# Differential attention at the head of a decoder: the key product two units behind the query product, the first value product behind the scores, two loads counted by themselves

**Profile.** How to read it: one execution, slowest core, us unless ns; L and a number is a source line. 1 busy time by engine, 2 the same in 40 slices (tenths; PEclk the granted TensorE clock), 3 DMA queues, 4 the chain that set the end, 5 groups by cost and what they waited for, 6 DMA issues and landing times.

```text
span 1406.3 us, 20724 instructions
## 1 busy us (share of the span) xinstructions
PE 1282.9 (91%) x7490; PEld 879.7 (63%) x7490; DVE 863.1 (61%) x1780; ACT 738.8 (53%) x1908; POOL 262.5 (19%) x286
## 2 busy tenths in 40 slices
PE   5988999899999999899999998999999998899853
PEld 3656666456565658677777777886566565556431
DVE  3787776565857653466546466515665775876744
ACT  3878786675767562111111122233877676786731
POOL 3332332000100000502000012202121222322222
PEclk8999997999999999999999999999999999999995
DMA  6012000200000000111113003020000000000000
GB/s 241 1 69 84 37 1 24 118 1 1 1 1 1 1 1 0 42 40 59 41 40 145 1 1 150 0 97 39 1 1 1 1 1 1 1 9 0 9 1 15
DMA packets 11906, 44.94 MB, mean 32 GB/s; under 512 B 4496, under 2 KB 7312, under 8 KB 9376
## 3 DMA queue, kind: packets, MB, share of 16 engines
q1 hardware_dynamic: 10368, 41.39, 7.9%
q0 software_dynamic: 1008, 2.17, 0.6%
q10 hardware_dynamic: 432, 0.07, 0.0%
HBM read 42.58 MB, written 1.05 MB: 31 GB/s over the span
## 4 chain that ended last, share of the span: by engine, by line
PE 72%; DVE 11%; ACT 9%; issue 6%; POOL 2%; DMA 0%; POOLq 0%; ACTq 0%; DVEq 0%
PE banks L1573 34%; PE banks L1752 8%; PE banks L1740 8%; PE banks L1731 7%; PE banks L1861 4%; ACT work L925 2%; PE banks L1625 2%; PE banks L1864 1%; ACT work L884 1%; DVE x_nm L1202 1%; DVE a_nm L1166 1%; ACT work L1067 1%; POOL work L821 1%; DVE work L1186 1%; PE banks L1837 1%
## 5 line engine op out<-in xcount | busy, mean ns | idle before, releaser
L933 ACT ACTIVATE work<-banks 128x512 f32<-128x512 f32 x256 | 140.0, 594 | 129.9 <-PE banks L1740 129.0
L925 ACT ACTIVATE work<-banks,x_nm 128x512 f32<-128x512 f32 x256 | 174.0, 692 | 39.5 <-DVE x_nm L1202 39.3
L1202 DVE TENSOR_REDUCE x_nm<-banks 128x2 f32<-128x1024 f32 x128 | 156.1, 1220 | 52.2 <-PE banks L1731 51.2
L1740 PEld LDWEIGHTS banks<-ident,work 128*128 128x128 f32 x1024 | 109.2, 141 | 120.7 <-issue 86.1
L1740 PE MATMUL banks<-ident,work 128*128 128x128 f32 x1024 | 143.2, 281 | 22.3 <-ACT work L915 10.4
L1573 PE MATMUL banks<-XT,fold 128*128 128x256 f32 x608 | 151.8, 386 | 1.7 <-ACT work L915 1.0
L1731 PE MATMUL banks<-side,work 64*128 64x512 f32 x512 | 144.5, 639 | 2.1 <-ACT work L925 1.1
L1752 PE MATMUL banks<-work,kvr 128*64 128x256 f32 x1024 | 127.8, 393 | 1.4 <-DVE work L1511 0.7
L884 ACT ACTIVATE work<-banks,a_nm 128x256 f32<-128x256 f32 x256 | 118.6, 487 | 16.4 <-DVE a_nm L1166 13.9
L1573 PEld LDWEIGHTS banks<-XT,fold 128*128 128x128 f32 x608 | 107.9, 190 | 27.3 <-issue 13.2
L839 POOL TENSOR_TENSOR work<-work 128x512 f32<-128x512 f32 x64 | 68.3, 1068 | 281.7 <-DVE work L1398 281.7
(11 more groups left out here) (221 smaller groups left out, 2191.2 us busy)
## 6 DMA issues: line engine op xcount, KB each, us to landing
staged<-in_chunks SPq DMA_DIRECT2D x8, 2304.0 KB, 9.1
staged<-in_m_experts SPq DMA_DIRECT2D x8, 1344.0 KB, 5.8
work<-in_d_w SPq DMA_DIRECT2D x2, 1024.0 KB, 11.4
X<-in_x SPq DMA_DIRECT2D x4, 256.0 KB, 4.5
work<-in_d_win SPq DMA_DIRECT2D x1, 1024.0 KB, 8.0
out_x<-X SPq DMA_DIRECT2D x4, 256.0 KB, 2.1
work<-in_a_wq SPq DMA_DIRECT2D x1, 512.0 KB, 4.1
work<-in_a_wk SPq DMA_DIRECT2D x1, 512.0 KB, 6.5
```

The costliest lines, as they stand in the source:

```text
L925: ins = act.activation(x_P[:, i % 3, a, :], view(scores, 2, LC)[:, a, :], ACT.Exp, bias=x_nm[:, i % 4, a:a + 1], accum_out=x_rs[:, i % 4, ...
L933: free(act.activation(turned(i, a), view(e, LT, P), ACT.Copy), e)
L1202: dve.tensor_reduce(x_nm[:, i % 4, :], view(e, 2, LC), AX.X, ALU.max, negate=True)\
L1740: ins = pe.transpose(view(e, LT, P)[:, k], x_P[:, i % 3, a, k * P:(k + 1) * P], ident[:, :])
```

**Timings so far.**

| | before |
|---|---|
| median of 3 runs | 1407.44 us (1407.09 to 1409.71) |
| the profiled execution | 1408.34 us, span in the profile 1406.3 us |
| TensorE busy over the span | 1282.9 us, 91% |
| VectorE, ScalarE, GpSimd busy | 61%, 53%, 19% |
| TensorE busy in 60 to 100, 100 to 140, 140 to 180, 180 to 220 us | 34.80, 36.68, 36.29, 35.17 of 40 us |
| identity, from issue to landing | 2.9 us (issued at 0.73) |
| lambda, from issue to landing | 6.7 us (issued at 1.73) |

**Computes.**

```python
n = layernorm(x)
q1, k1, q2, k2, v = (n @ w.T for w in (q1_w, k1_w, q2_w, k2_w, v_w))   # in heads
a = softmax(q1 @ k1.T / 4) - lam[h] * softmax(q2 @ k2.T / 4)
x = x + (a @ v) @ o_w.T
# then cross attention, experts, a gated convolution with an MLP, cross attention, a quantised MLP
```

**Change tried.** In the list of steps, the key product of the next four units moves from the unit after the query product to the second unit after it. The value product of the first batch moves from ahead of the first scores to behind the scores of the second unit. The first key product takes a buffer of the ring TURN in place of QUERIES. The identity and the key weights get a semaphore each: the first transpose waits for the identity alone, and the first key product for its weights alone; the value and output weights are waited for at the first value product.

```diff
@@ schedule() @@
     add("a_q", 0)
     add("a_k", 0)
-    add("a_v", 0)
     for i in range(n + 6):
...
-        if i < n and i % 4 < 2 and i // 4 + 1 < n // 4:
-            add(("a_q", "a_k")[i % 4], i // 4 + 1)
+        if i < n and i % 2 == 0 and i // 4 + 1 < n // 4:
+            add(("a_q", "a_k")[i % 4 // 2], i // 4 + 1)
+        if i == 1:
+            add("a_v", 0)
@@ decoder() @@
             ring = RINGS.get(e[0], TURN) if attention else ANY
+            if e == ("a_k", 0):
+                ring = TURN
@@ loads @@
-            sp.dma_start(a_wk, d["a_wk"]).then_inc(a_weights, 16)
+            sp.dma_start(a_wk, d["a_wk"]).then_inc(ak_weights, 16)
             sp.dma_start(a_wv, d["a_wv"]).then_inc(a_weights, 16)
...
-            act.dma_start(ident[:, :], d["ident"]).then_inc(consts_loaded, 16)
+            act.dma_start(ident[:, :], d["ident"]).then_inc(ident_loaded, 16)
             act.dma_start(qmask[:, :], d["qmask"]).then_inc(consts_loaded, 16)
@@ TensorE: xt, a_in, a_v @@
                 if xt_no[(kind, b)] == 0:
-                    pe.wait_ge(consts_loaded, 48)
+                    pe.wait_ge(ident_loaded, 16)
...
-                        pe.wait_ge(*((aq_weights, 16) if e[0] == "a_q" else (a_weights, 48)))
+                        pe.wait_ge(*((aq_weights, 16) if e[0] == "a_q" else (ak_weights, 16)))
...
             def a_v(e):
                 b = e[1]
+                if b == 0:
+                    pe.wait_ge(a_weights, 32)
```

More of the change, by code:

```diff
@@ L554, in decoder @@
         consts_loaded = sem("consts_loaded")
+        ident_loaded = sem("ident_loaded")
         a_weights = sem("a_weights")
+        ak_weights = sem("ak_weights")
         half_set = sem("half_set")
@@ L860, in a_q @@
                 if e[1] == 0:
-                    act.wait_ge(consts_loaded, 48)
+                    act.wait_ge(consts_loaded, 32)
                 for m in range(2):
@@ L1173, in a_inverse @@
                 if i == 0:
-                    dve.wait_ge(consts_loaded, 48)
+                    dve.wait_ge(consts_loaded, 32)
                     link(dve.tensor_scalar(neg_lambda[:, :], neg_lambda[:, :], -1.0, None, ALU.mult))
@@ L1417, in w_table @@
             def w_table(e):
+                dve.wait_ge(ident_loaded, 16)
                 dve.wait_ge(w_indices, 80)
```

**Effect.** Run time went down by 1.3%.

| | before | after |
|---|---|---|
| median | 1408.58 us (1407.09 to 1411.28, 4 runs) | 1390.47 us (1388.43 to 1391.30, 4 runs) |
| ratio | | 0.9866, 95% interval 0.9849 to 0.9883 |
| the profiled execution, its span | 1408.34, 1406.3 us | 1390.50, 1388.7 us |
| TensorE busy | 1282.9 us | 1279.4 us |
| mean granted clock | 0.972 | 0.975 |

The kernel became 18 us faster, and the predicted range (1389 to 1402) holds the time. TensorE's busy time hardly changed: what went is idle time, and time at the lower clock.

What follows compares the result with a forecast made beforehand. In attention, an unoverlapped chain bounds the start; then TensorE is fullest but waits for mixed rows and the one query buffer. Gains of 5 (start) and 6 us (keys) give 1407.4 - 11 = 1396.4 us, range 1389 to 1402.

Steps and rivals of the forecast that it cites:

- The first step, the start: Attention's opening loads and products: less waiting brings the first scores near 13.5 us, and 5 us of gain stay.
- of some 6 us I keep 5 by the third unit: Start of attention: the value product's 3.5 us, now between scores 1 and 2, and its eviction take some gain back.
- The second step, the key product: Steady part of attention: the key product, one unit later, no longer waits for the query eviction; 6 us gained.
- of 8.5 us I keep 6: Steady part of attention: of 8.5 us of waits for the query eviction, 6 us are kept, as downstream engines set the pace.
- The first wait, 1.9 us: Start of attention: 1.9 of the 10.4 us of waits for the query eviction, said to be already counted there.
- the start's terms: Before the first scores: 1.3 us identity wait, 2.0 weight wait and 3.4 value product go; 0.4 key copy is added.
- whether the mix would give or take: Steady part of attention: some of TensorE's 14.2 us of waits for the mix may shrink, or take time back.
- the strongest other way: TensorE's clock in attention: two more stretches at 0.82, not 1.00, cost 13 us, ending about 1409 us; slower: chance 0.03.

**Why the prediction was right in its range, and where it was wrong.**

Attention is 64 units of two heads and 128 queries, 16 to a batch. The start of a unit's maxima on VectorE marks it below, and half clock is a granted clock of 0.50.

**The main cause.** Once in four units, the key product waited for the one buffer that the query product had just filled, until ScalarE had evicted it: 10.4 us in 11 waits before, none after. With only the key products moved one unit back, and the start left alone, the kernel took 1391.35 us against 1411.51 us, ratio 0.9864; the whole change has 0.9866. With no product moved, but the key products given another buffer, it took 1398.81 us, ratio 0.9908. So the buffer wait alone is about two thirds of the gain by the times. By the traces, where the clock did not change, it is 2.55 of 3.1 us for each batch. The rest came with the new order, about 0.5 us a batch, and with fewer falls of TensorE's clock. In 60 to 300 us, the profiles of the three kernels with moved key products show 6.8, 10.2 and 6.8 us at half clock, and those of the five others 13.7 to 30.7 us.

**The first step, the start: the chain was right, what it leaves was wrong.** The forecast had the first scores near 13.5 us; they started at 13.59. Of the lead at the first scores, some 6 us, it kept 5. At unit 9 the new kernel was only 0.3 us ahead of the old one. The step that failed is "of some 6 us I keep 5 by the third unit": with the new start alone, 1.77 us were left at the third unit. The forecast priced the moved products by durations at whatever clock they had had. The scores took 2.08 us each at 13.59 and 17.60 us, not 1.13, and the query product between them took 2.07 us. These longer times cost 1.9 of the 5.2 us of lead between the first two units. TensorE then stood 13.6 us at half clock in the first 60 us, against 10.2 us before. That the lower clock took most of the lead is supported by the new kernel with some of its early products made twice: it stood 3.4 us at half clock there and was 7.44 us ahead at unit 9. Of that, 2.9 us were there before anything was repeated.

This part swings from one execution to the next: a kernel that equals the old one in its first 39 units stood 17.1 us at half clock in it and lost 1.5 us by unit 9. The start alone had a median of 1406.48 us against 1411.51, ratio 0.9962 (0.9948 to 0.9976), but in its trace it was behind the old kernel from unit 6 to 56. Its median clock was 0.971 against 0.967, which by the spread of the old kernel's executions is worth 3 to 4 of these 5 us, an estimate; why its clock was higher stays open. Added to the moved keys it gave nothing measurable.

**The second step, the key product: right in its mechanism, mis-sized.** The wait went, the time from the scores ahead of it to those behind it fell from 3.71 to 1.91 us, and maxima and exponentials followed. The term that was mis-sized is "of 8.5 us I keep 6": 8.5 was the sum of the waits without the first, while the key product's own 1 us also left the path in those units. The first wait, 1.9 us, was said to be counted in the start, but none of the start's terms holds it. With only the key products moved, the third unit gained 2.35 us on the first. Without the clock the trace shows 3.1 us for each batch of 16 units, 9.1 us from unit 9 to 55 and 2.2 us from there to the end of attention, 11.3 us in all. The two waits of TensorE, for the query eviction and for the mix, went from 24.6 to 10.2 us together. The forecast had left open whether the mix would give or take; it gave 4.0 us. In return the wait for a scores buffer grew by 0.9 us, and 1.8 us of waits for the copied keys came, where 0.4 had been forecast ahead of the first scores and 0.61 were measured.

**The clock: named as the risk, and it was a gain.** The prediction put the strongest other way at two more stretches at 0.82. The forecast gave the clock no term in its sum. The low stretches became fewer: 6.8 us at half clock in 60 to 300 us, where it had been 23.9. By the units, this was worth 6.6 of the 18.2 us in the profiled pair. The amounts are borne out by a run that only filled two pauses of the old kernel with repeated products: both falls vanished, with 1.4 and 5.2 us gained at their places, although its median fell by only 3 us. The Trainium skill, "TensorE: Matmul & The Clock Gate", section "What's actually happening", says that the array runs at half or at full rate by how busy it has been, and that the same kernel can run a different number of its first matmuls slowly, by where its start meets a timing of the chip's own. The rows agree with the two rates: the granted clock is 0.50 or 1.00 but for stretches that hold a change. They also agree that the start differs between executions: the same instructions had 10.2 us at half clock in the first 60 us of one and 17.1 us in another. Within one execution, the same pause of 1.51 us went with a fall at 156 us and with none at 100 us.

**The sum.** Forecast: 5 for the start, 6 for the keys. Found, in the profiled pair: 0.3 by unit 9, start included, 11.3 for the keys, 6.6 for the clock. One term was too high and two were too low. That the time still fell inside the range, near its lower end, is luck in the sum and no proof of its parts.

**What to carry to other kernels.**

When two products share one buffer and follow each other closely, the second pays for the eviction of the first with the busiest engine idle: put independent work between them, or give one a buffer that is free at that time. Here the removed wait gave its length and more, as it stood on the engine that sets the pace. An earlier first product gave little, as the work behind it was then done at the lower clock. Before crediting a reordering with its whole gain, mark the same step of every unit in both traces: even growth is the reordering, and jumps are something else, here the clock.

**What the runs showed of the hardware that was not expected.**

Making two sets of scores of the old kernel a second time, useless work on TensorE, made it 3 us faster (ratio 0.9979, 0.9965 to 0.9992). In its trace two falls of the clock are gone.

Much of the scatter of one program goes with the clock. Of 11 executions of the kernel before on one chip, the fastest took 1405.94 us at a mean granted clock of 0.974, the slowest 1414.47 us at 0.966: 8.5 us for 0.008. The clock is not all of it: one of the 11 took 1411.20 us at 0.972.

No single pause decides a fall. Two kernels in which the same scores were made twice had the same pause of 0.82 us behind them, and TensorE was busy for 2.99 us in the 4 us up to its end in both. The clock stayed up in the old kernel and fell in the one whose key products had another buffer. What decides it was not settled.
